# Expert part of a metaformer kernel: pairs worked by twos, both mixings in a row

**Profile.** How to read it: one execution, slowest core, us unless ns; L and a number is a source line. 1 busy time by engine, 2 the same in 40 slices (tenths; PEclk the granted TensorE clock), 3 DMA queues, 4 the chain that set the end, 5 groups by cost and what they waited for, 6 DMA issues and landing times.

```text
span 121.6 us, 3891 instructions
## 1 busy us (share of the span) xinstructions
PE 111.0 (91%) x1389; PEld 88.4 (73%) x1389; DVE 81.2 (67%) x212; ACT 82.8 (68%) x219; POOL 69.6 (57%) x111
## 2 busy tenths in 40 slices
PE   6999899999999999999988799999999999999621
PEld 6899687979898999888777677566766677666410
DVE  1048999995346566977999773365676566756961
ACT  4046515657864468268989478999989999999310
POOL 2049999703300079655589002669978879788360
PEclk9999999999999999999999999999999999999997
DMA  2999300000000000000031445434311211121122
GB/s 55 323 326 277 82 5 0 5 0 8 0 5 8 0 5 0 5 0 0 0 69 41 95 102 106 95 66 88 88 46 49 86 43 43 49 78 54 43 86 86
DMA packets 9841, 7.66 MB, mean 63 GB/s; under 512 B 992, under 2 KB 9568, under 8 KB 9824
## 3 DMA queue, kind: packets, MB, share of 16 engines
q1 hardware_dynamic: 9824, 7.43, 22.3%
HBM read 3.23 MB, written 2.10 MB: 44 GB/s over the span
## 4 chain that ended last, share of the span: by engine, by line
PE 66%; DVE 14%; ACT 7%; issue 4%; POOL 3%; DMA 2%; SPq 0%; DVEq 0%; POOLq 0%; ACTq 0%
PE ps L448 11%; PE ps L581 10%; PE ps L373 10%; PE ps L535 8%; PE ps L390 4%; PE ps L411 4%; PE ps L601 4%; PE ps L382 3%; ACT h_s L722 3%; DVE var L822 3%; PE ps L457 3%; DVE tm L827 2%; PE ps L591 2%; DMA xs<-in_x 2%; POOL zr_s L802 2%
## 5 line engine op out<-in xcount | busy, mean ns | idle before, releaser
L756 POOL TENSOR_TENSOR rstd<-var,minus_half 128x8 f32<-128x8 f32 x16 | 27.2, 1722 | 13.0 <-DVE var L822 13.0
L722 ACT ACTIVATE h_s<-ps,b_sel,back_sel 128x256 f32<-128x256 f32 x64 | 31.1, 580 | 1.8 <-PE ps L535 1.2
L793 POOL TENSOR_TENSOR w_s<-w_all,w_sel 128x64 f32<-128x64 f32 x64 | 17.8, 309 | 10.3 <-DVE onehot_w L1038 8.4
L802 POOL TENSOR_TENSOR zr_s<-zv_s,minus_half 128x4 f32<-128x4 f32 x16 | 16.4, 1025 | 7.2 <-DVE zv_s L1056 7.0
L373 PE MATMUL ps<-consts,xs 128*128 128x128 f32 x128 | 18.3, 298 | 0.7 <-DVE xs L928 0.5
L373 PEld LDWEIGHTS ps<-consts,xs 128*128 128x128 f32 x128 | 16.6, 207 | 2.1 <-issue 1.0
L581 PE MATMUL ps<-h_s,w_s 128*64 128x256 f32 x128 | 17.3, 392 | 0.5 <-DVE b_mix L1041 0.3
L448 PE MATMUL ps<-V,T 64*64 64x65 f32 (+1 forms) x448 | 17.1, 221 | 0.1
L535 PE MATMUL ps<-tl_split,w_split 128*128 128x256 f16 x128 | 16.8, 274 | 0.0
L625 ACT ACTIVATE sq<-ps 128x512 f32<-128x512 f32 x16 | 9.5, 597 | 10.4 <-PE ps L373 10.4
L1049 DVE SCALAR_TENSOR_TENSOR z_s<-ps,b_mix,tl_cm 128x256 f32<-128x256 f32 x16 | 7.7, 484 | 12.7 <-PE ps L581 12.7
(11 more groups left out here) (125 smaller groups left out, 181.0 us busy)
## 6 DMA issues: line engine op xcount, KB each, us to landing
xs<-in_x SPq DMA_DIRECT2D x8, 256.0 KB, 5.3
tl_split<-tl_half SPq DMA_DIRECT2D x32, 64.0 KB, 2.1
out_y<-xs SPq DMA_DIRECT2D x16, 128.0 KB, 1.7
w_all<-in_w SPq DMA_DIRECT2D x3, 256.0 KB, 6.3
smalls<-in_smalls SPq DMA_DIRECT2D x1, 178.0 KB, 5.6
consts<-in_consts SPq DMA_DIRECT2D x1, 97.5 KB, 4.7
consts<-in_consts SPq DMA_DIRECT2D x1, 64.0 KB, 1.9
```

What stands on the lines that cost most here:

```text
L722: a = nc.scalar.activation(h_s[:, r, b, k, :], ps_h[r][:, at:at + TOK], ACT.Gelu, scale=of_pair(back_sel, 2 * i + b)[:, k:k + 1], bias=of_ ...
L756: nc.gpsimd.tensor_tensor(rstd[:, n, j, :], var[:, n, j, :], minus_half[:, 0:4 * HP], ALU.pow)\
L793: a = nc.gpsimd.tensor_tensor(w2_s[:, r, b, k, :], w2_all[:, bass.ds(e, 1), :].rearrange("f e c -> f (e c)"), of_pair(w_sel, 2 * i + b)[:, ...
L802: nc.gpsimd.tensor_tensor(zr_s[:, r, :], zv_s[:, r, :], minus_half[:, 0:4], ALU.pow).then_inc(s_zr, 1)
```

**Timings so far.**

- median of 3 runs: 123.24 us (123.1 to 124.45)
- the profiled execution's own time: 123.48 us
- its span in the trace: 121.6 us
- mean granted TensorE clock: 0.993
- busy in the span: PE 111.0 us (91%), PEld 88.4 (73%), ACT 82.8 (68%), DVE 81.2 (67%), POOL 69.6 (57%)
- busy in 94 to 100 us of the span: PE 6.00, ACT 5.63, POOL 4.80, DVE 3.52 us
- mean of one `square_z`, 256 columns (L731, 80 to 108 us): 397 ns
- mean of one square of 512 columns in an earlier stage (L625): 597 ns
- mean of one `inverse_root_z`, 4 elements (L802): 1025 ns
- first `gelu` starts; last `gelu` ends: 74.89 us; 112.67 us

**Reference program.**

```python
t = _to_tokens(x)                                   # (32, 256, 64)
# in _L0_ffn_ref, on the normalised tokens
routing_weights = jax.nn.softmax(routing_weights * scale, axis=-1)
...
top_w, top_i = jax.lax.top_k(rw_tok, K)             # K = 2, the same for all tokens of an image
top_w = jax.nn.softmax(top_w, axis=-1)
h = jax.nn.gelu(jnp.einsum('nd,edf->enf', xf, W1) + b1[:, None, :], approximate=False)
y = jnp.einsum('enf,efd->end', h, W2) + b2[:, None, :]
...
out = jnp.einsum('ne,end->nd', w_dense, y).reshape(B, S, D)
out = _layer_norm(out + x, gamma, beta)
...
t = t + out
```

**Modification.** Fourteen of the pairs are worked as seven units of two; the last two pairs are units of one. TensorE's order in a unit is hidden, turn_z of the unit before, hidden, turn_out of the unit before that, then both mixings. The two pairs of a unit share a bank of `ps_y`, of `ps_zc` and of `ps_zt`, so that the square, the variance, the inverse root, the normalisation, `finish` and the store are one instruction per unit, of twice the size. Both residual additions wait for the second mixing. `w2_s` and `h_s` have four slots in place of two. All the engines' orders are written out; the hardware loops are gone.

```diff
-DEPTH = 4
+SLOTS = 4
+TWOS = (PAIRS - 2) // 2
...
-        w2_s = sb("w2_s", [128, 2, 2, TOPK, C])
-        h_s = sb("h_s", [128, 2, 2, TOPK, TOK])
-        z_s = sb("z_s", [128, 2, TOK])
-        zq_s = sb("zq_s", [128, 2, 4, C + 1])
-        zv_s = sb("zv_s", [128, 2, 4])
-        zr_s = sb("zr_s", [128, 2, 4])
-        zn_s = sb("zn_s", [128, 2, 2, 128])
+        w2_s = sb("w2_s", [128, SLOTS, 2, TOPK, C])
+        h_s = sb("h_s", [128, SLOTS, 2, TOPK, TOK])
+        z_s = sb("z_s", [128, 2, 2, TOK])
+        zq_s = sb("zq_s", [128, 2, 2, 4, C + 1])
+        zv_s = sb("zv_s", [128, 2, 2, 4])
+        zr_s = sb("zr_s", [128, 2, 2, 4])
+        zn_s = sb("zn_s", [128, 2, 2, 2, 128])
...
-        ps_y = bank(4)[:, 0:TOK]
-        ps_zc = bank(5)[:, 0:TOK]
-        ps_zt = [bank(6 + r)[:, 0:TOK] for r in range(2)]
+        last = range(PAIRS - 2, PAIRS)
+        y_bank, zt_bank, zc_bank = dict(zip(last, (0, 2))), dict(zip(last, (1, 3))), dict(zip(last, (4, 7)))
+        def of_bank(single, shared, i):
+            return bank(single[i])[:, 0:TOK] if i in single else bank(shared)[:, (i % 2) * TOK:(i % 2 + 1) * TOK]
+        def ps_y(i):
+            return of_bank(y_bank, 4, i)
+        def ps_zt(i):
+            return of_bank(zt_bank, 6 + (i // 2) % 2, i)
+        def ps_zc(i):
+            return of_bank(zc_bank, 5, i)
+        def unit_pairs(u):
+            return range(2 * u, 2 * u + 2) if u < TWOS else range(u + TWOS, u + TWOS + 1)
+        def unit(a, u):
+            i = unit_pairs(u)
+            return a[:, (i[0] // 2) % 2, i[0] % 2:i[0] % 2 + len(i)]
+        def unit_bank(ps_of, u):
+            i = unit_pairs(u)
+            if len(i) == 1:
+                return ps_of(i[0])
+            return bank(6 + u % 2) if ps_of is ps_zt else bank(5)
...
-        def over_pairs(engine, turn):
-            last = PAIRS - 2
-            for i in range(DEPTH):
-                turn(i, i % 2)
-            with engine.Fori(DEPTH, last, 2) as i:
-                for r in range(2):
-                    turn(i + r, r)
-            for i in range(last, PAIRS + DEPTH):
-                turn(i, i % 2)
...
+            for u in range(TWOS + 2):
+                i = unit_pairs(u)
+                pairs = slice(i[0], i[-1] + 1)
+                sp.wait_ge(s_o, u + 1)
+                sp.dma_start(out_cm[:, pairs, :], xs[:, pairs, :]).then_inc(s_out, 16)
+            sp.wait_ge(s_out, 16 * (TWOS + 2))
...
-            def mix(i, r):
+            def mix(i):
                 pe.wait_ge(s_gelu, i + 1)
                 pe.wait_ge(s_w2s, i + 1)
-                if follows(i, 1):
-                    pe.wait_ge(s_z, i)
+                if i >= 2 and i not in y_bank:
+                    pe.wait_ge(s_z, 2 * (i // 2))
                 for k in range(TOPK):
                     for b in range(2):
-                        mm = nc.tensor.matmul(ps_y[b * C:(b + 1) * C, :], w2_s[:, r, b, k, :], h_s[:, r, b, k, :],
-                                              start=(k == 0), stop=(k == TOPK - 1))
+                        mm = nc.tensor.matmul(ps_y(i)[b * C:(b + 1) * C, :], w2_s[:, i % SLOTS, b, k, :],
+                                              h_s[:, i % SLOTS, b, k, :], start=(k == 0), stop=(k == TOPK - 1))
                 mm.then_inc(s_y, 1)
-            def turn_z(i, r):
-                pe.wait_ge(s_z, i + 1)
-                if follows(i, 2):
-                    pe.wait_ge(s_zn, i - 1)
-                for h in range(2):
-                    mm = nc.tensor.transpose(ps_zt[r][:, h * HALF:(h + 1) * HALF], z_s[:, r, h * HALF:(h + 1) * HALF],
-                                             const("ident"))
+            def turn_z(u):
+                if 2 <= u < TWOS:
+                    pe.wait_ge(s_zn, u - 1)
+                for i in unit_pairs(u):
+                    pe.wait_ge(s_z, i + 1)
+                    for h in range(2):
+                        at = slice(h * HALF, (h + 1) * HALF)
+                        mm = nc.tensor.transpose(ps_zt(i)[:, at], z_s[:, (i // 2) % 2, i % 2, at], const("ident"))
                 mm.then_inc(s_zt, 1)
-            def turn_out(i, r):
-                pe.wait_ge(s_zn, i + 1)
-                if follows(i, 1):
-                    pe.wait_ge(s_o, i)
-                for h in range(2):
-                    mm = nc.tensor.transpose(ps_zc[:, h * HALF:(h + 1) * HALF], zn_s[:, r, h, :], const("ident"))
+            def turn_out(u):
+                pe.wait_ge(s_zn, u + 1)
+                if 1 <= u < TWOS:
+                    pe.wait_ge(s_o, u)
+                for i in unit_pairs(u):
+                    for h in range(2):
+                        mm = nc.tensor.transpose(ps_zc(i)[:, h * HALF:(h + 1) * HALF], zn_s[:, (i // 2) % 2, i % 2, h, :],
+                                                 const("ident"))
                 mm.then_inc(s_zc, 1)
+            numbers = expert_numbers(ON_PE, 1)
             pe.wait_ge(s_rv, routed("b2_mix"))
-            for i in range(1, PAIRS + DEPTH):
-                r = i % 2
-                if 2 <= i < PAIRS:
-                    hidden(i, numbers)
-                run(mix, i - 1, 1 - r)
-                if i % 2 and i + 1 < PAIRS:
-                    numbers = expert_numbers(ON_PE, (i + 1) // 2)
-                run(turn_out, i - 4, r)
-                run(turn_z, i - 2, r)
+            mix(0)
+            hidden(2, numbers)
+            mix(1)
+            hidden(3, numbers)
+            numbers = expert_numbers(ON_PE, 2)
+            for u in range(1, TWOS):
+                hidden(2 * u + 2, numbers)
+                turn_z(u - 1)
+                hidden(2 * u + 3, numbers)
+                if u >= 2:
+                    turn_out(u - 2)
+                mix(2 * u)
+                mix(2 * u + 1)
+                if u + 1 < TWOS:
+                    numbers = expert_numbers(ON_PE, u + 2)
+            mix(PAIRS - 2)
+            turn_z(TWOS - 1)
+            mix(PAIRS - 1)
+            turn_z(TWOS)
+            turn_out(TWOS - 2)
+            turn_z(TWOS + 1)
+            for u in range(TWOS - 1, TWOS + 2):
+                turn_out(u)
...
+            def square_z(u):
+                act.wait_ge(s_zt, u + 1)
+                if 2 <= u:
+                    act.wait_ge(s_zv, u - 1)
+                nc.scalar.activation(unit(zq_s, u)[:, :, :, 0:C], unit_bank(ps_zt, u).rearrange("t (i a c) -> t i a c", c=C, a=4),
+                                     ACT.Square, scale=float(C) ** -0.5).then_inc(s_zq, 1)
             act.wait_ge(s_rv, routed("back_sel"))
-            over_pairs(act, turn)
+            gelu(0)
+            split_high(2 * GROUPS - 2)
+            gelu(1)
+            split_high(2 * GROUPS - 1)
+            gelu(2)
+            gelu(3)
+            for u in range(1, TWOS):
+                gelu(2 * u + 2, [0])
+                square_z(u - 1)
+                gelu(2 * u + 2, [1])
+                gelu(2 * u + 3)
+            for u in range(TWOS - 1, TWOS + 2):
+                square_z(u)
...
+            def inverse_root_z(u):
+                pool.wait_ge(s_zv, u + 1)
+                if u >= 2:
+                    pool.wait_ge(s_zn, u - 1)
+                powers = minus_half[:, 0:4 * len(unit_pairs(u))].rearrange("t (i a) -> t i a", a=4)
+                nc.gpsimd.tensor_tensor(unit(zr_s, u), unit(zv_s, u), powers, ALU.pow).then_inc(s_zr, 1)
             pool.wait_ge(s_prep, 5)
             pool.wait_ge(s_rv, routed("b1_sel"))
             numbers = expert_numbers(ON_POOL, 0)
             pool.wait_ge(s_rv, routed("w_sel"))
-            scale_w2(0, 0, numbers)
-            for i in range(PAIRS + DEPTH - 1):
-                r = i % 2
-                run(inverse_root_z, i - 3, 1 - r)
-                if i + 1 < PAIRS:
-                    if r:
-                        numbers = expert_numbers(ON_POOL, (i + 1) // 2)
-                    scale_w2(i + 1, 1 - r, numbers)
+            for u in range(2):
+                for i in range(2 * u, 2 * u + 2):
+                    scale_w2(i, numbers)
+                numbers = expert_numbers(ON_POOL, u + 1)
+            for u in range(1, TWOS):
+                for i in range(2 * u + 2, 2 * u + 4):
+                    scale_w2(i, numbers)
+                if u + 1 < TWOS:
+                    numbers = expert_numbers(ON_POOL, u + 2)
+                inverse_root_z(u - 1)
+            for u in range(TWOS - 1, TWOS + 2):
+                inverse_root_z(u)
...
+            def add_residual(i):
+                dve.wait_ge(s_y, i + 1 if i in y_bank else 2 * (i // 2) + 2)
+                if i >= 4:
+                    dve.wait_ge(s_zt, i // 2 - 1)
+                nc.vector.scalar_tensor_tensor(z_s[:, (i // 2) % 2, i % 2, :], ps_y(i), b2_mix[:, i:i + 1], tl_cm[:, i, :],
+            def variance_z(u):
+                dve.wait_ge(s_zq, u + 1)
+                if u >= 2:
+                    dve.wait_ge(s_zr, u - 1)
```

(93 more changed lines are left out.)

**Estimate beforehand.** TensorE was taken to bound the kernel, with ScalarE next; 1.6 us from rounds and 0.9 from the start, 2.5 gained, less 1.4 lost at the end, gave 1.1 us gained: 122.1 us, range 120.9 to 123.6.

**After the run.** The edit saved 0.53% of the run time.

The changed kernel takes 122.67 us (median of 20 runs, 121.84 to 123.73) for 123.15 (median of 20, 122.81 to 124.45); the ratio is 0.9947, 95% interval 0.9927 to 0.9966. That is 0.5 us faster. The profiled execution took 122.86 us, its span is 120.8 us.

A forecast was written before the change was run, and what follows sets the result against it.

The forecast's parts named there:

- The round of TensorE: Steady loop: two 64-row mixings in a row pay entering and leaving once; 4.65 us per two pairs for 4.94.
- The rounds and the start: Up to the last hidden stage: 1.6 us from five and a half rounds, about 0.9 at the start; about 2.5 together.
- ScalarE set the pace at the start: First pairs: ScalarE limits there, so doing its squares later brings TensorE about 0.9 us forward.
- The strongest way to slower: Every unit: late residual additions or double ScalarE steps make TensorE wait 0.3 us; round stays 4.94 us, kernel 124.3 us.
- The end: From the start of the fifteenth hidden to the last finish: 13.35 us for 11.95 before.
- 1.4 us lost: Loss from the fifteenth hidden to the last finish, taken off the 2.5 us gained earlier.
- one mixing more behind the loop: After the loop: one mixing more is left than before, part of the 1.4 us lost; not priced singly.
- the doubled inverse root: Last unit of two, on GpSimd: its inverse root takes 1.72 us for 1.03.
- the queue behind it on GpSimd: After the last unit of two: the single inverse roots queue behind its double one; not priced singly.

**Why the prediction was right on the direction and twice too high in the gain.**

The kernel became 0.5 us faster (122.67 us for 123.15, ratio 0.9947, interval 0.9927 to 0.9966), where 122.1 us was forecast (1.1 us gained), with a range of 120.9 to 123.6. The chances gave 0.44 to a gain of under 1%, which is what came, and as much to a larger one. The main cause of the outcome, counted in the two profiled executions from the first gelu (44.62 us before, 44.24 after): 2.4 us are gained up to the fifteenth hidden stage, 1.13 of them by shorter rounds of TensorE and 1.26 at the start, and the end gives back 2.0. By the traces most of the 1.26 us is work of TensorE put off, and it returns as 0.91 us of mixing and transposes behind the fifteenth hidden; TensorE's clock falls to half in the wait for GpSimd's inverse roots (0.72 us); and waits that count units in order, not by slot, cost 0.33 us.

**The round of TensorE: mechanism right.** The forecast was 4.65 us per two pairs for 4.94, since the change into and out of the 64-row mixing is paid once and not twice. The trace has 4.66 for 4.95. With the mixings apart again, and all else as changed, the round was 4.88 us. So 0.22 of the 0.29 us are the mixings in a row. That agrees with the Trainium skill, TensorEngine Tiling (Array Packing), section Key Properties, by which a change of the tiling mode drains TensorE; two mixings in a row took 1.88 us for 2.02.

**The rounds and the start: near in sum, wrong in the cause of one part.** Forecast were 1.6 us from five and a half rounds and 0.9 from the start, 2.5 together; the trace has 1.13 us from four rounds and 1.26 from the start, 2.39 together. The forecast had ScalarE set the pace at the start, so that moving its squares behind later gelus would bring TensorE forward. In the kernel before, the chain of waits lay on TensorE from 79.21 us on, and ScalarE's two squares at 81.33 and 83.38 us held nothing up. What changed is TensorE's own order: between its second mixing and the seventh hidden it has 52 products and transposes for 68, with one mixing and, of two pairs, both the transposes to tokens (turn_z) and those back (turn_out) put off, and needs 7.31 us for 8.58. Only now does TensorE wait there for gelus (0.36 and 0.17 us), and only now can it matter that ScalarE does ten gelu instructions in a row from 79.12 to 83.83 us; what the later squares are worth then was not measured apart. The first one and a half rounds, which the forecast priced at the full saving, are in this stretch. The two misses cancel, so the near agreement of the sums is luck. With the mixings apart again the start won as much and 0.29 us more, so none of it comes from the mixings in a row. That kernel took 0.54 us more, with overlapping intervals, where its rounds alone cost 0.88.

**The strongest way to slower** was a wait of TensorE in every unit, as both residual additions come behind the second mixing. It did not come about: TensorE was busy for all of the 24 us from 88 to 112 us. The additions wait for both mixings because the two pairs share a bank. The Trainium skill, PSUM — Partial Sum Buffer, section PSUM bank collisions raise a hardware error, says that two engines must not touch one bank in the same 32 partitions at the same time; no run here shows a collision.

**The end: the term that failed.** The forecast followed the end from the fifteenth hidden and got 13.35 us to the last finish for 11.95, "1.4 us lost". Measured were 13.95 for 11.94, 2.0 us lost. The sum had no term for the clock. TensorE stood idle for 2.01 us while GpSimd did the inverse root of the last unit of two; the granted clock was 0.50 from about its end on, and the last eight transposes took 1.54 and 0.69 us. With nine products of no use put on TensorE in its idle time there, the clock stayed at 1.00, the transposes took 0.87 and 0.44 us, and the whole stretch 13.24 us, 0.11 from the forecast. Over the runs of the changed kernel the two at a mean clock of 0.990 took 121.84 and 121.88 us, ten at 0.975 to 0.979 took 122.64 to 123.00. But the mean clock is not all: with the idle products the five runs at 1.000 spread from 121.58 to 122.66 us. The medians of the runs with and without the idle products differ by less (0.22 us alone; 0.37 us with the shorter waits, 121.82 for 122.19, overlapping intervals), so how much the idle products gain on average stays open. What stays open too is why the clock fell there: the profile shows that it did, after 2.01 us of idle TensorE, and that it did not when TensorE was kept busy. The Trainium skill, TensorE: Matmul & The Clock Gate, section What's actually happening, has the array's clock at half rate or at full, set by how busy TensorE has been; the 0.50 and 1.00 of the trace agree.

**What the 1.4 us consisted of** was half right. The forecast named one mixing more behind the loop. From the fifteenth hidden to the end of the last mixing it is 7.20 us for 6.29, 0.91 us more, for one mixing and two pairs' transposes more, less what the mixings in a row save. It also named the doubled inverse root and the queue behind it on GpSimd. The double one takes 1.64 us, where the forecast took 1.72 from another stage, and single ones take 1.01. But with the waits set to the unit that last used the slot and the clock at 1.00, the end from the last mixing on took 5.70 us for 5.65 before the change. So the doubled steps and the queue cost 0.05 us there on balance, and 0.33 us (6.03 us with the idle products and the old waits, for 5.70) was a wait that the counting of units brought in. The forecast names no such wait, so that its 13.35 us come so near to 13.24 is luck in part. With them removed and the idle products in, the kernel took 121.69 us (four runs) and 121.82 us (six), ratios 0.9863 and 0.9882.

Not settled: whether the last four pairs worked singly would be better. The one run of that (122.94 us) had a finish placed ahead of the last residual addition on VectorE, which held it back by 1.5 us.

**What to carry to other kernels.**

A stage shortened by working in larger units must be judged together with its drain: count what is left when the last unit enters. A step that the new order puts later makes the start look faster (1.26 us here) and comes back in the drain (0.91 us here); only the 1.13 us of the rounds grow with the number of units. When units of two sizes share slots, let each wait name the last user of the slot and not the unit counted before. In the drain, look at the granted clock of TensorE's last instructions too: here they lay on the chain and took 1.54 us for 0.87.

**What the runs showed of the hardware.**

The clock fell after 2.01 us of idle TensorE in one profiled execution and not after 1.68 us in another, and the mean clocks of 20 executions of the changed kernel spread from 0.975 to 0.990, with 0.9 us between the two ends. In the kernel with nine idle products five executions at 1.000 still spread over 1.1 us (121.58 to 122.66), so the clock is not the only thing that varies; the first gelu of eight profiled kernels started between 73.86 and 75.46 us, behind the same work. In the profiled execution of the kernel with nine idle products in the end the clock was 0.50 from 74 to 76 us, far ahead of the edit; its instructions there and the 1.12 us of idle time 6 us earlier are the same as in the changed kernel, where the clock was 1.00. This was not followed up. GpSimd's power took 1.01 us for four columns and 1.64 us for eight in the expert part.
